# Row-scalar shifts for the normalizations, and one residual moved to GpSimd, in a four-layer graph network kernel

### What does this kernel compute?

```python
h = jnp.maximum(_layernorm(x), 0.0);  x = x + relu(adj @ (h @ W) + b)                    # layer 0
h = jnp.maximum(_layernorm(x), 0.0)                                                      # layer 1
y = relu(h_i @ W1[:H] + h_j @ W1[H:] + b1) @ W2 + b2                                     # all pairs i, j
x = x + sum_j adj[i, j] * (layernorm(y) * gamma + beta)
h = jnp.maximum(_layernorm(x), 0.0);  x = x + (D^-1/2 (adj + I) D^-1/2) @ (h @ theta) + bias   # layer 2
h = jnp.maximum(_layernorm(x), 0.0)                                                      # layer 3
x = x + mask * (relu(((1 + eps) * h + adj^T @ h) @ W1 + b1) @ W2 + b2)
# _layernorm(x) = (x - mean) / sqrt(var + 1e-5), over the features
```

### What was edited?

The shift of each normalization, one operation on 128x4 with two tensors (the means and RS), becomes four operations on 128x1, each with one tensor and two scalars per row. For layer 2, the products with DINV become four operations for RSD and four for NMD, and NM is no longer computed there. The residual of U (X + H) moves from VectorE to GpSimd, right behind the scaling of the same chunk, and GpSimd waits once for the first stage's additions.

```diff
             def norm_shift(L, n, c):
                 dve.wait_ge(L.rstd, n + 1)
-                nc.vector.scalar_tensor_tensor(out=NM[c][:], in0=MV[c][:, :, 0], scalar=-1.0, in1=RS[c][:],
-                                               op0=ALU.mult, op1=ALU.mult).then_inc(L.scale, 1)
+                for b in range(NB):
+                    ins = nc.vector.tensor_scalar(NM[c][:, b:b + 1], MV[c][:, b, 0:1], RS[c][:, b:b + 1], -1.0,
+                                                  ALU.mult, ALU.mult)
+                ins.then_inc(L.scale, 1)
...
# GpSimd
+            def residual2(n, c, k):
+                pool.wait_ge(u_scaled, n + 1)
+                nc.gpsimd.tensor_tensor(chunk(X, n), chunk(X, n), H[c][:], ALU.add).then_inc(x2_ready, 1)
...
+            pool.wait_ge(beta_added, CHUNKS + SLOTS)
...
             def step3(r, q):
                 on(scale_u, r, q, 0)
+                on(residual2, r, q, 0)
                 on(add_bias2, r, q, 1)
                 on(add_diagonal, r, q, 2)
...
# VectorE
-            def residual2(n, c, k):
-                dve.wait_ge(u_scaled, n + 1)
-                nc.vector.tensor_tensor(chunk(X, n), chunk(X, n), H[c][:], ALU.add).then_inc(x2_ready, 1)
...
             def scale2(n, c, k):
+                norm_rstd(ln[2], n, c)
+                dve.wait_ge(ln[2].rstd, n + 1)
+                for b in range(NB):
+                    g = n * NB + b
+                    ins = nc.vector.tensor_scalar(RSD[c][:, b:b + 1], RS[c][:, b:b + 1], DINV[:, g:g + 1], None, ALU.mult)
+                ins.then_inc(ln[2].scale, 1)
                 dve.wait_ge(ln[2].scale, n + 1)
-                nc.vector.tensor_tensor(RSD[c][:], RS[c][:], DINV[:, bass.ds(n * NB, NB)], ALU.mult)
-                nc.vector.tensor_tensor(NMD[c][:], NM[c][:], DINV[:, bass.ds(n * NB, NB)],
-                                        ALU.mult).then_inc(ln[2].scaled, 1)
+                for b in range(NB):
+                    ins = nc.vector.tensor_scalar(NMD[c][:, b:b + 1], MV[c][:, b, 0:1], RSD[c][:, b:b + 1], -1.0,
+                                                  ALU.mult, ALU.mult)
+                ins.then_inc(ln[2].scaled, 1)
...
             def step3(r, q):
                 on(residual3, r, q, 2)
-                if (r, q) not in ((0, 0), (0, 1)):
-                    on(residual2, r, q, 0)
                 on(stats3, r, q, 2)
                 if (r, q) not in ((0, 0), (0, 1)):
                     on(stats2, r, q, 0)
                 on(scale_shift(ln[3]), r, q, 2)
                 if (r, q) != (0, 0):
-                    on(scale_shift(ln[2]), r, q, 0)
                     on(scale2, r, q, 0)
                 on(residual4, r, q, 4)
```

More of the change, by code:

```diff
@@ L816, in _ @@
             dve.wait_ge(setup_step, 7)
-            residual2(0, 0, 0)
             stats2(0, 0, 0)
             pair(ITERS - 1, BODY - 2)
-            scale_shift(ln[2])(0, 0, 0)
             scale2(0, 0, 0)
-            residual2(1, 1, 0)
             stats2(1, 1, 0)
```

### What did one profiled run look like?

How to read it: one execution, slowest core, us unless ns; L and a number is a source line. 1 busy time by engine, 2 the same in 40 slices (tenths; PEclk the granted TensorE clock), 3 DMA queues, 4 the chain that set the end, 5 groups by cost and what they waited for, 6 DMA issues and landing times.

```text
span 2746.2 us, 77185 instructions
## 1 busy us (share of the span) xinstructions
PE 2626.4 (96%) x19585; PEld 2285.7 (83%) x19585; DVE 2615.3 (95%) x10707; ACT 2650.6 (97%) x18115; POOL 2608.9 (95%) x7056
## 2 busy tenths in 40 slices
PE   6889999999999999999999999999999999999977
PEld 4579899888888888888888888888888888888855
DVE  7879999999999999999999999999999999999998
ACT  6889999999999999999999999999999999999966
POOL 4699999999999999999999999999999999999954
PEclk9999999999999999999999999999999999999989
DMA  4400000000000000000000000000000000000012
GB/s 100 114 22 7 7 7 7 5 6 7 7 7 4 7 7 7 7 5 7 7 7 5 6 7 7 7 4 7 7 7 7 4 7 7 7 5 21 2 36 73
DMA packets 77837, 39.36 MB, mean 14 GB/s; under 512 B 28624, under 2 KB 77392, under 8 KB 77392
## 3 DMA queue, kind: packets, MB, share of 16 engines
q1 hardware_dynamic: 77392, 34.43, 4.7%
HBM read 23.93 MB, written 10.49 MB: 13 GB/s over the span
## 4 chain that ended last, share of the span: by engine, by line
POOL 88%; DVE 7%; ACT 2%; PE 2%; issue 1%; DMA 0%; SPq 0%; DVEq 0%; POOLq 0%; ACTq 0%
POOL ARENA L400 88%; DVE ST L589 2%; DVE NM L604 1%; DVE MV L595 1%; ACT ARENA L460 1%; PE PS L874 1%; DVE X L832 1%; DVE X L846 0%; PE PS L965 0%; DVE ARENA L640 0%; DVE X L779 0%; DVE X L620 0%; ACT ARENA L488 0%; DVE ARENA L746 0%; DVE S L616 0%
## 5 line engine op out<-in xcount | busy, mean ns | idle before, releaser
L400 POOL TENSOR_SCALAR ARENA<-NA,PB 128x128 f32<-128x128 f32 x6912 | 2459.6, 377 | 0.0
L746 DVE SCALAR_TENSOR_TENSOR ARENA<-PS,W,ARENA 128x128 f32<-128x128 f32 x8064 | 2177.0, 333 | 0.2
L528 ACT ACTIVATE JUNK<-PS 128x128 bf16<-128x128 f32 x8192 | 2166.3, 360 | 5.8 <-PE PS L965 5.6
L528 ACT ACTIVATION_READ_ACCUMULATOR JUNK<-PS 128x1 f32 x8192 | 2023.0, 291 | 0.0
L965 PE MATMUL PS<-NW2C,ARENA 128*128 128x128 f32 x14848 | 2007.6, 276 | 0.3
L965 PEld LDWEIGHTS PS<-NW2C,ARENA 128*128 128x128 f32 x14848 | 1905.6, 192 | 108.7 <-issue 71.1
L956 PE MATMUL PS<-AROWS,SEL 128*128 128x512 bf16 x2048 | 778.4, 380 | 7.8 <-DVE ARENA L746 7.3
L965 PEld LDWEIGHTS PS<-W2C,ARENA 128*128 128x128 f32 x1536 | 252.5, 189 | 191.8 <-issue 177.9
L514 ACT ACTIVATE ARENA<-NA,PB 128x128 f32<-128x128 f32 x768 | 360.0, 472 | 1.9 <-POOL ARENA L365 1.9
L965 PE MATMUL PS<-W2C,ARENA 128*128 128x128 f32 x1536 | 328.6, 296 | 30.3 <-POOL ARENA L400 12.6
L956 PEld LDWEIGHTS PS<-AROWS,SEL 128*128 128x128 bf16 x2048 | 203.6, 99 | 26.8 <-DVE ARENA L746 16.9
(11 more groups left out here) (99 smaller groups left out, 767.2 us busy)
## 6 DMA issues: line engine op xcount, KB each, us to landing
ARENA<-in_adj SPq DMA_DIRECT2D x32, 256.0 KB, 4.0
a_scratch<-ARENA SPq DMA_DIRECT2D x16, 384.0 KB, 3.5
AROWS<-a_scratch SPq DMA_DIRECT2D x64, 96.0 KB, 2.1
X<-in_x SPq DMA_DIRECT2D x16, 256.0 KB, 4.0
ADJS<-in_adj SPq DMA_DIRECT2D x64, 64.0 KB, 1.8
out_x<-X SPq DMA_DIRECT2D x16, 256.0 KB, 2.4
W<-in_L_gnn_W SPq DMA_DIRECT2D x4, 64.0 KB, 3.2
B0R<-in_L_gnn_b SPq DMA_DIRECT2D x1, 64.0 KB, 4.3
```

The costliest lines, as they stand in the source:

```text
L400: ins = nc.gpsimd.tensor_scalar(HID[:, slot(k), u, :], NA[:, g // GPG * P:g // GPG * P + P], PB[:, j:j + 1], -BIG, ALU.min, ALU.max)
L528: ins = nc.scalar.activation(JUNK[:, b % (BANKS // 2), u, :], PS[:, b, u * P:u * P + P], ACT.Square, accum_out=VAR[:, slot(k), i:i + 1])
L746: ins = nc.vector.scalar_tensor_tensor(out=part, in0=z, scalar=W[:, pslot(k), w:w + 1], in1=part, op0=ALU.mult, op1=ALU.add)
```

### How fast was the old version?

| | before |
|---|---|
| time of the profiled execution | 2747.97 us (span 2746.2 us) |
| busy share PE, VectorE, ScalarE, GpSimd | 96%, 95%, 97%, 95% |
| busy in 2650 to 2700 us (third stage): PE, VectorE, ScalarE, GpSimd | 40.30, 48.44, 38.52, 27.58 us |
| granted TensorE clock over the span | 0.993 |

### Faster or slower?

About level: a run takes 0.25% less time than it did.

| | before | after |
|---|---|---|
| median | 2749.22 us (20 runs) | 2742.61 us (20 runs) |
| ratio after/before, 95% interval | | 0.9975, 0.9967 to 0.9984 |
| time of the traced execution | 2747.97 us | 2724.18 us |
| span of the traced execution | 2746.2 us | 2722.5 us |

The kernel is faster by 6.6 us (0.25%). The two traces differ by 23.8 us, most of which is not the change: runs of either kernel come at two levels about 21 us apart, and 22.4 us of the difference lie between the first and the third stage, where the diff touches only the first pieces of layer 2, at its end. GpSimd's 6912 operations there have a median of 365 ns in the trace of before and 362 ns in this one, and 6912 * 3 ns = 21 us. GpSimd is busy without a gap there, so its rate sets the length of that stage.

The account below looks back on a forecast made before the run. The prediction took VectorE to bound the third stage, with TensorE behind ScalarE's root limiting the gain. From 2748.8 us it took 10 us for the third stage and 4 for the first: 2735 us, range 2727 to 2744 us.

Parts of the forecast that it names:

- the 10 us forecast for this stage: Third stage: a gain near 0.7 us per step, the residual's time on VectorE, over some 14 steps.
- the long shift: Third stage: the shift on 128x4 took 1.14 us, read as a two-tensor SBUF operation waiting for GpSimd's 1.26 us multiply.
- The rival by which it too would wait: Third stage: row-scalar operations also wait for GpSimd, a step grows about 1 us, ending near 2763 us; slower had 0.05.
- The price of the small operations: Third stage, VectorE: four small operations overlap and cost about 0.35 us, as four aggregations of 157 ns span 0.38 us.
- VectorE's own saving: Third stage, per step: VectorE alone, without residual and waiting shift but with twelve small operations, would save about 1.1 us.
- The second bound: Third stage: the step's last residual waits for TensorE, behind ScalarE's root, holding the gain near 0.7 us.
- The forecast sum: Whole kernel: 2748.8 us less 10 in the third stage and 4 in the first makes 2735 us.
- the 4 us forecast for this stage: First stage: a step of 7.76 us gets about 0.3 us shorter, over 14 steps.

### Why was the prediction wrong?

**The outcome.** Forecast were 2735 us and a gain of 14; measured are 2742.61 against 2749.22 us, a gain of 6.6, and 7.0 by the medians of a second comparison (2721.39 against 2728.42). The direction was right and the size half. The main cause of the small gain is that VectorE, which bounds the third stage, got little time back: its step there fell from 6.79 us (6.75 and 6.82 in turn) to 6.54, by 0.25 us, where 0.7 was forecast, because each of the twelve small operations that replace four costs more than was assumed. It fell in ten or eleven steps, not in fourteen. Of the 10 us forecast for this stage the pairs of traces show 2.6 to 3.8.

**Where the gain lies.** It is not in the third stage alone. With the loads of the first stage issued a step earlier in both kernels, which keeps late loads out of the comparison, the traces differ by 9.3 us (the medians by 8.4): 3.7 in the first stage, 1.9 between it and the last pair sums, 3.8 in the third stage. With the loads as they were, the pair of traces with equal durations in the second stage has 0.6, 0.7 and 2.6 us.

**The bound, and the waits: right.** The prediction took VectorE for the bound of the third stage, and the long shift for a two-tensor operation that waits for GpSimd. VectorE is busy in 29.0 of 30 us before and 29.1 after. With only the residual moved, the two shifts of a step took 0.84 and 1.23 us, each ending with GpSimd's operation, where 0.16 us is its free duration, and the kernel took 2731.1 us against 2728.4 before. The row-scalar form took 202 to 215 ns in all 192 cases. The rival by which it too would wait did not come about.

**The price of the small operations: the step that failed.** The prediction took 0.35 us for four of them, from four aggregations of 157 ns that overlap to 0.38 us. Measured are 205 ns each and 0.58 us for four, one starting every 0.125 us; and with the four products of RS with DINV left out the step fell from 6.54 to 5.93 us, so four cost 0.61 us where the next operation needs their result, and 0.50 where it doesn't. From the start of each group to what follows it, the three take 1.61 us, not 1.05. That is 0.56 us of the 0.8 by which VectorE's own saving, forecast as 1.1 us, fell short.

The second normalization of a step makes this visible: its three small two-tensor operations had not waited in the step shown (0.16 us each, 0.55 us from the reciprocal to the next work), and what replaces them needs 1.31 us, 0.76 more. The balance of that step closes on the traces: the residual gone, 0.59 us from its start to the next; the waiting shift of 1.14 us replaced, 1.06 - 0.50 = 0.56 us; 0.76 us given back, and 0.11 us in which the statistics now wait for the residual ahead of them. That is 0.28 us less, and from 6.82 us it makes 6.54. In the steps of 6.75 us the second shift waits instead of the first (0.88 us), and the sum comes to 0.21 us.

The Trainium skill, page VectorE: DVE Perf Modes, section on the TRN2 errata, says that operations with an SBUF source pay a fixed cost per instruction and that many small tiles pay it each time. The trace agrees in kind: one element per row costs 205 ns, and four per row cost 161 ns in the form before.

**The second bound: also wrong.** The prediction let the gain stop near a step of 6.1 us because the last residual would wait for TensorE behind ScalarE's root. With four of the small operations left out the step was 5.93 us, VectorE still busy in 29.13 of 30 us, and the kernel took 2716.5 us. So TensorE did not hold the step at 6.1. Without this bound the forecast gain would have been 0.4 us larger per step (1.1 instead of 0.7), so by luck the one error hid part of the other.

**The parts need each other.** The residual alone on GpSimd made the step 7.12 us (2731.1 us), the new shifts alone 7.01 us (2730.0 us); that is 2.7 and 1.6 us more than before (2728.4), and the intervals of both ratios, 0.9999 to 1.0019 and 0.9998 to 1.0016, still hold 1: no gain from either. Together 6.54 us and 2721.4. Moved alone, the addition makes GpSimd's stretch longer and catches a second shift; changed alone, the shifts cost 0.76 us of VectorE's time per step to save one wait of 0.56. The forecast sum priced the parts one by one and did not ask this.

**The first stage: the step right, the stage wrong.** Its step fell from 7.76 to 7.36 us, 0.40 where 0.3 had been forecast. But loads of adj that land late, behind a store in the same queue, lengthen two or three steps in each of the four traces that have the new shifts, once to 10.0 us; in the longest of each trace of the changed kernel, 9.6 and 10.0 us, part of the time is TensorE at the lower clock behind its wait. The last product of A but two came at 138.1 to 139.5 us in these four and at 135.7 with early loads. With the old shifts it came at 140.3 in one trace, at 142.5 in another and at 139.7 with early loads, so two traces are few to say that the shorter step meets late loads more often. The last product of A came at 151.1 and 154.0 us in the two traces of the changed kernel and at 151.7 before; the 2.9 us between the two are not the loads, since the product ahead of it came at 145.6 and 145.7 us, but the clock: it was granted at 0.50 behind that in the slower one, and at 1.00 until 152 us in the other. With the loads issued a step earlier it came at 147.4 us in the changed kernel and at 151.1 in the one before, 3.7 us apart, and the whole took 2718.5 against 2726.8 us: a difference of 8.4 instead of 7.0 us by the medians. So the 4 us forecast for this stage were nearly there, and late loads, with the lower clock behind them, hid a part.

**Left out of the sum.** Two of the moved additions had stood on VectorE among the last pair sums. In the two kernels with early loads, the part between the last product of A and the last row of pair sums took 2454.7 us with them and 2452.8 without, so 1.9 us; with the residual alone moved it took 2452.6 and with the shifts alone changed 2455.6. In the traces at GpSimd's slower rate the difference was 0.7.

### What carries over to other kernels?

When many short operations replace one that waits, price them from the same form (operands, row scalars) and not from a cheaper neighbour: their number times their start-to-start time, against the wait they remove. A small VectorE operation with two SBUF tensors beside a busy GpSimd cost the rest of GpSimd's operation here, and neither the new form nor the moved work paid alone: try the two together. A shorter step in a pipelined stage is only as good as the loads that feed it: look at the idle time on DMA, and at TensorE's granted clock behind it, before the gain is counted.

### What did the runs show of the hardware that was not expected?

- VectorE's row-scalar operation on 128x1 took 202 to 215 ns, longer than the two-tensor operation on 128x4 without a wait (161 ns).
- The wait between VectorE and GpSimd goes both ways: GpSimd's addition of 1.27 us took 1.71 us when VectorE's two-tensor addition had started 0.10 us ahead of it.
- TensorE's granted clock fell to 0.50 behind a wait of 2.26 us for a late load (in 102 to 104 us of one trace), and in another trace it was 0.50 in 146 to 162 us, where the same two matmuls took 2.07 us instead of 1.13.
- GpSimd's operation in the second stage has a median of 365 ns in some runs and 362 ns in others, of one and the same kernel, which makes 21 us here. Its additions in the third stage shift too (L446 in the two traces of the changed kernel: 1272 and 1267 ns). What sets the level stays open; no run was made for it.
